# A two-layer attention and expert kernel: two edits to the order of transfers in its first attention layer

**Profile.** The page is one execution under the profiler, slowest core; times in us unless marked ns, Lnnn a source line. Parts: engine busy times, 40 slices in busy tenths (PEclk is TensorE's granted clock), DMA queues, the critical chain, the costliest instruction groups (busy, mean ns, idle before and its releaser), DMA issues. The chain is left out here.

```text
span 1530.9 us, 45714 instructions
## 1 busy us (share of the span) xinstructions
PE 1313.0 (86%) x16549; PEld 1078.0 (70%) x16549; DVE 1081.7 (71%) x3442; ACT 842.5 (55%) x1570; POOL 831.6 (54%) x992
## 2 busy tenths in 40 slices
PE   1789999899999997399999989279999999879998
PEld 0367777777777785398999989057777777657776
DVE  6768988888898885355444444458778888567775
ACT  1267666667676765255555555035665566534444
POOL 4446877787887754566666666344444453012120
PEclk9899999999999998599999999569999999979999
DMA  5667766777677734122222221589899887212121
GB/s 174 218 185 210 230 207 207 221 222 220 194 217 214 215 106 157 59 59 59 60 60 60 58 57 54 140 240 253 252 258 265 253 243 223 76 58 73 63 89 42
DMA packets 183987, 239.26 MB, mean 156 GB/s; under 512 B 37744, under 2 KB 147184, under 8 KB 176608
## 3 DMA queue, kind: packets, MB, share of 16 engines
q1 hardware_dynamic: 164608, 209.51, 44.8%
q0 software_dynamic: 13024, 25.91, 7.1%
q10 hardware_dynamic: 6144, 1.06, 0.4%
HBM read 148.34 MB, written 87.00 MB: 154 GB/s over the span
## 5 line engine op out<-in xcount | busy, mean ns | idle before, releaser
L727 DVE TENSOR_REDUCE L_neg_max<-L_ps_mx 128x2 f32<-128x496 f32 (+1 forms) x768 | 490.8, 661 | 125.4 <-PE L_ps_mx L884 122.4
L594 ACT ACTIVATE L_p<-L_ps_sc 120x512 f32<-120x512 f32 (+1 forms) x768 | 419.4, 597 | 250.0 <-PE L_ps_sc L871 243.3
L884 PE MATMUL L_ps_mx<-stack_k,stack_q 118*128 118x248 bf16 (+1 forms) x2048 | 298.8, 250 | 49.7 <-DMA stack_q<-L_q_rows 37.1
L871 PE MATMUL L_ps_sc<-stack_q,stack_k 122*120 122x128 bf16 (+1 forms) x3072 | 299.5, 221 | 19.3 <-DMA stack_q<-L_mT 18.7
L871 PEld LDWEIGHTS L_ps_sc<-stack_q,stack_k 122*120 122x120 bf16 (+1 forms) x3072 | 238.1, 123 | 72.4 <-issue 33.5
L905 PE MATMUL L_ps_o<-L_p,L_v 120*18 120x128 f32 (+1 forms) x6144 | 221.7, 277 | 1.9 <-ACT L_o_sb L621 1.5
L884 PEld LDWEIGHTS L_ps_mx<-stack_k,stack_q 118*128 118x128 bf16 x2048 | 141.9, 100 | 109.4 <-DMA stack_q<-L_q_rows 42.8
L905 PEld LDWEIGHTS L_ps_o<-L_p,L_v 120*18 120x18 f32 (+1 forms) x6144 | 148.2, 98 | 37.7 <-issue 24.2
L1470 DVE TENSOR_TENSOR M_hT<-M_act_a,M_ps_g 128x384 f32<-128x384 f32 x135 | 74.8, 554 | 135.2 <-ACT M_act_a L1444 83.0
L1261 POOL DMA_INDIRECT routed_in<-R_xn,R_slot x128 | 127.1, 993 | 42.3 <-issue 35.2
L1393 POOL DMA_INDIRECT routed_out<-M_y,M_x x135 | 132.1, 978 | 28.6 <-issue 18.4
(11 more groups left out here) (197 smaller groups left out, 2226.0 us busy)
## 6 DMA issues: line engine op xcount, KB each, us to landing
L_q_rows<-L_q_parts_sb SPq DMA_DIRECT2D x192, 192.0 KB, 3.6
stack_q<-L_q_rows SPq DMA_DIRECT2D x192, 192.0 KB
stack_k<-L_k_rows SPq DMA_DIRECT2D x96, 372.0 KB
stack_k<-L_k_rows SPq DMA_DIRECT2D x96, 180.0 KB
L_k_rows<-L_k_parts_sb SPq DMA_DIRECT2D x32, 372.0 KB, 4.2
M_x<-routed_in SPq DMA_DIRECT2D x135, 66.0 KB
x<-L_out SPq DMA_DIRECT2D x32, 256.0 KB, 4.8
L_x<-routed_out POOLq DMA_DIRECT2D x32, 256.0 KB
```

The lines of the kernel that those rows point to most:

```text
L594: nc.scalar.activation(p_t[t][u % 2][:, quarter * 4 * S:(quarter + 1) * 4 * S], ps_sc[n % NSC][0:KEYS[t], :], ACT.Exp).then_inc(sc_read, 1)
L727: nc.vector.tensor_reduce(neg_max[:, b, kk * HPB:(kk + 1) * HPB], v, AX.X, ALU.max, negate=True).then_inc(max_read, 1)
L871: last = mm(ps_sc[n % NSC][0:KEYS[t], j * S:(j + 1) * S], k_st[p][:, b // 2, h, b % 2, k0:k0 + KEYS[t]], q_st[p][:, b // 2, h, b % 2], sta ...
L884: last = mm(ps_mx[i % NMX][:, j * NK:(j + 1) * NK], q_st[p][0:TERM_TOP, b // 2, h, b % 2], k_st[p][0:TERM_TOP, b // 2, h, b % 2], start=Tr ...
```

**Old kernel.**

| | us |
|---|---|
| median of 3 runs | 1522.85 |
| lowest and highest of them | 1521.89, 1530.57 |
| span of the profiled execution | 1530.9 |
| first attention layer, within it | about 40 to 600 |
| steps 1 to 13 of that layer (101.1 to 543.2) | 442.1 |

**Reference program.**

```
x = x + attention0(layernorm(x), keys and values = side @ W + b, joined with 120 context tokens)  # 16 heads of 8
x = x + experts0(layernorm(x))     # top 2 of 8 experts, silu(a) * g
x = x + attention1(layernorm(x), keys and values from the context alone)
x = x + experts1(layernorm(x))     # top 2 of 8 small experts, gelu
```

**Change tried.** In SP's step of the first layer, `write_q(1)` moves from in front of the wait for `k_written` and `load_k(0)` to behind `load_q(0)`, for every step (before, only where group g does not exist yet). In ACT's step of the first layer, the two shift DMAs for pair 0 of group g+1 are issued at place (5, 1) and no longer at (6, 0). The second attention layer keeps its order.

```diff
@@ SP, step(g), KP_FIRST branch
                         wait_apart(sp, q_split, g2.n + 1, passed)
                         write_q(0)
-                        if g.exists:
-                            write_q(1)
                         wait(sp, k_written, (g2.n + 1) * 32)
                         free(0)
                         load_k(0)
...
                     load_q(0)
-                    if not g.exists:
+                    if first or not g.exists:
                         write_q(1)
@@ ACT, step(g)
                         if (u, place) == ((1, 2) if first else (2, 0)) and g.exists:
                             send_shifts(g, 1)
-                        if (u, place) == ((6, 0) if first else (6, 1)) and (g + 1).exists:
+                        if (u, place) == ((5, 1) if first else (6, 1)) and (g + 1).exists:
                             send_shifts(g + 1, 0)
```

**Estimate beforehand.** PE's 26.7 us of waits for the query stack and shift rows were taken as the bound; 22.2 - 3.6 + 2.2 + 3.6 - 2.6 = 21.8 us off 1522.85 gave 1501 us, range 1493 to 1516.

**After the run.** Run time went down by 1.4%.

| | kernel before | changed kernel |
|---|---|---|
| median, executions | 1522.37 us, 4 | 1504.51 us, 4 |
| lowest to highest | 1520.33 to 1530.57 | 1501.2 to 1508.41 |
| span of the profiled execution | 1530.9 | 1499.5 |

The ratio of changed to before is 0.9855 (95% interval 0.9815 to 0.9895), so 1.5% faster; by the two medians it is 1.2%.

A forecast was written before the change was run, and what follows sets the result against it.

The forecast's parts named there:

- What bounds the kernel: First layer, steps 1 to 13: PE waits 13.9 us for the query stack and 12.8 us for shift rows.
- The writes leave the way: SP's queue before `load_k(0)`: without pair 1's three writes the stack lands 2.2 us earlier, bounds 0 and 2.5.
- Where the writes stand now: Pair 1's writes behind `load_q(0)`: over 6 us of cover before unit 4 and ACT's next `QP`, cost 0.
- The shift rows: ACT's issue at (5, 1): no cost to ACT, landing 2 us sooner, at 338.0 against a need at 338.8.
- common backlog: DMA queues: the alternative to turns by packet, in which the shift rows would gain from both edits.
- The sum: Whole change: 21.8 us saved, 19.6 of it over 13 steps, so 32.5 us a step instead of 34.0.
- the 8 us between span and median: Profiled execution above the median, place unknown; if partly long waits of this kind, the median gains a little less.
- Rival 1: PE's step start: shift rows still arrive last, their 12.8 us stay, gain 13 us, 1510 us; chance 0.14.
- Rival 2: Units 0 to 5: DVE takes the transfer's place, half of PE's win is lost, gain 11 us, 1512; chance 0.14.
- Rival 3: SP before `load_q(0)`: longer wait for `write_q(0)`, deciding from a landing of 5.7 us, 1540 us; chance 0.05.
- Rival 4: SP before `load_k(0)`: key writes hold it where it was, so the edit does nothing, 1522 us; chance 0.03.
- The clock: PE in steps 1 to 13: of 4.3 us of slow clock, 3.6 goes with the waits, 0.7 at step 1 stays.

The follow-up runs named there:

- the run with idle DMAs: Kernel before with pair 1's three writes behind the loads and six added 2 KB DMAs in front of the first key load: 1549.87 us, ratio 1.014.
- the writes alone: Kernel before with only pair 1's three writes moved behind the first pair's stack loads, shift rows still at (6, 0): 1499.41 us, ratio 0.9896.

**Why the prediction was right, and where its terms were off.**

The likeliest case came true, with 3.5 us between forecast and median. By its steps:

*What bounds the kernel.* Right. PE's waits for transfers at the start of a step were the loss, and their removal is the gain: 26.7 us of waits before, under 3.5 after, steps of 32.0 us, clock 1.00.

*The writes leave the way.* Right in effect and in size. I gave two prices, 2.3 us of packets and 2.5 us of issue, and explained the lateness by the packets in front. The run with idle DMAs and the packets' start times show the issue as the larger part: it moved the start of the loads by 2.4 us, and the bytes added about one. That fewer bytes at the same number of DMAs would have brought little follows from it, but was not run.

*Where the writes stand now.* Right: no wait at unit 4, and a cover of some 9 us (over 6 predicted) was measured by using it up.

*The shift rows.* The term "a landing 2 us sooner" was right as a landing (some 4 us in the step looked at) and wrong as a part of the sum. Their 12.8 us are gone without it, by the other edit alone: 0.2 and 1.1 us are left. In the sentences on the skill I had concluded that moving the writes does nothing for them; it takes the whole wait away. The Trainium skill's rule of turns by packet ("DMA: Bandwidth & Descriptors", "Queues, rings and completion order") was the premise, and I read it as one row packet for one stack packet. The traces do not show that: with the shift rows moved alone, 72 row packets moved in a microsecond in which SP's queue moved 28. The skill's packet holds several descriptors, and whether an entry of the trace is one of these packets no run here shows, so it was my reading that failed, and the rule is not tested. What fits the four orders best is the "common backlog" that I had set against it: rows stand behind the loads issued before them, and gain from both edits.

*The sum.* In the profiled executions the layer, from its first to its last score, went from 535.7 us (61.7 to 597.4) to 508.5 us (61.9 to 570.4): 27.2 us against my 21.8. The two terms that I had charged as left over or given back are what is missing: 3.6 us for steps with a slow write (none remained), and 2.6 us for DVE (PE waits for DVE's maxima 1.6 us in 8 places, against 0.4 in 2 before, so 1.2 us were given back). With them the sum would have been 27 us. What saved the forecast is the other side: by the medians of three sessions the change brings 17 to 22 us, less than the layer in the profiles. I had named the 8 us between span and median and said that the gain could be smaller for it. It was, though no run shows that it was for that reason. Two errors met, and the closeness of 3.5 us is in part luck.

*The rivals.* Rival 1 (shift rows last) is refuted by the writes alone in its result; its reason, that the large packets set the landing, holds for rows issued at (6, 0), but those packets moved forward with the loads. Rival 2 (DVE) shows 1.2 us of the 11 it needed. Rival 3 (slower by a late `load_q(0)`): SP does wait there, about 1 us in nine of the steps, but the landing was 3.2 to 4.5 us and not 5.7, and `load_q(0)` moved up by 1.9 us. Its mechanism is real: the run with idle DMAs, in which the loads start late, is 1.4% slower. Rival 4 (key writes): 3.3 us in five steps.

*The clock.* 4.3 us of slow matmuls in steps 1 to 13 were predicted to shrink to 0.7. PE's busy time in them fell from 413.2 to 407.5 us, and 13 steps of 31.34 us are 407.4, so all 4.3 are gone.

**What to carry to other kernels.**

In a queue that is served in order, put what the next stage waits for in front of what only has to be done some time, and count both the bytes and the issues that stand ahead, since either can be the one that delays. When an engine waits for two transfers one behind the other at the same place, remove the cause of the later one first: taking away the earlier wait alone only renames it. A small transfer on another queue is delayed by the large ones issued before it, so an earlier issue and an emptier queue both help it. And compare the profiled execution with the median before its waits are turned into microseconds of gain.

**What the runs showed of the hardware that was not expected.**

- Small rows on ACT's queue (8 KB) wait, but for a few stragglers, for the large packets that SP's queue was given before them, and not for those given later: PE went on 7.5 us behind the end of their issue with one query and three key loads in front, and 3.7 us when only small packets were about. Issued behind the first key load, their packets were done 3.6 us behind the start of their issue, 7 us ahead of pair 0's last stack packet.
- The first large packet of a stack load starts 1.5 us (median of the steps) behind its issue, with or without small packets in front.
- A DMA of 16 rows of 128 bytes costs SP 0.58 us of issue (six in 3.46 us), as much as one of 192 KB (0.54 to 0.82 us).
- After three query writes the DMA engines run dry 1.5 us behind the last issue; the kernel in which their share then stood at 0.09 for 3 us a step was 1.4% slower.
- Two sets of executions of one and the same program differed by 0.6% in the ratio, with an interval that excludes 1, and by 0.3% in the medians of all.
